# First attention of a decoder: three 512-column blocks for two batches in place of four

### What does this kernel compute?

```python
# x: 32 x 128 x 128, H = 8, LV = 12
q = (x @ Wq.T).reshape(b, t, H, S)
k = (x @ Wk.T).reshape(b, t, H, S)
v = (x @ Wv.T).reshape(b, t, H, HD)
g = -softplus(x @ Wg.T + bg)
lam = softplus((x @ Wdl.T).reshape(b, t, H, LV) + Lparam)
G = cumsum(g, axis=1)
scores = einsum('bthd,bshd->bhts', q, k) * scale
logdecay = where(t >= s, G[t] - G[s], -inf)
lamw = einsum('bthl,tsl->bhts', lam, one_hot(level(t - s)))
A = scores * exp(logdecay) * lamw
y = einsum('bhts,bshd->bthd', A, v)
out = y.reshape(b, t, H * HD) @ Wo.T + x
result = layernorm(out) * ln_g + ln_b
```

### What does the change do?

Two batches, an even one and the odd one behind it, now make three blocks ("units") in place of four. The late block of each batch (queries 64 to 127, all 128 keys) stays. The two early blocks become one: partitions 0 to 63 hold keys 0 to 63 of the even batch, partitions 64 to 127 keys 0 to 63 of the odd one, and each matmul into it becomes two of 64 columns of weights, at column positions 0 and 64 of the array. The even step handles one block, the odd step two. VectorE's product from the early block into `aT` is two operations on 64 partitions; the part of `aT` with early queries and late keys is cleared once, by GpSimd. The output matmuls, and all that follows from them, come two steps after their batch and not one, and `qT` and `v` have three buffers in place of two. The loop has one step more, and in its step 32 the outputs of the last two batches follow one another.

```diff
@@ -215,6 +215,32 @@
 HALF = NB // 2 * H1 * TB
 PAIR = G * H1
 RINGED = (0, 1, 7)
+TH = T // 2
+UNITS1 = 3 * BATCH // 2
+
+
+def units_of(b):
+
+    return (3 * (b // 2),) if b % 2 == 0 else (3 * (b // 2) + 1, 3 * (b // 2) + 2)
+
+
+def early_of(b):
+
+    return 3 * (b // 2) + 1
+
+
+def late_of(b):
+
+    return 3 * (b // 2) + 2 * (b % 2)
+
+
+def is_early(u):
+    return u % 3 == 1
+
+
+def batch_of(u):
+
+    return u // 3 * 2 + (1 if u % 3 else 0)
 
 
 def level_constants():
...
@@ -280,8 +306,8 @@
         xnT = sbuf("s1_xnT", [P, 3, GT])
         qk = sbuf("s1_qk", [P, H1, D])
         vo = sbuf("s1_vo", [P, H1, D])
-        qT = sbuf("s1_qT", [P, 2, NB, H1, TB])
-        v = sbuf("s1_v", [P, 2, H1 * D])
+        qT = sbuf("s1_qT", [P, 3, NB, H1, TB])
+        v = sbuf("s1_v", [P, 3, H1 * D])
         raw = sbuf("s1_raw", [P, G, 1 + LEVELS, H1])
         pre = sbuf("s1_pre", [P, 1 + LEVELS, G, H1])
         log = sbuf("s1_log", [P, 1 + LEVELS, G, H1])
...
@@ -367,8 +394,8 @@
 
         for step in range(FIRST, LAST):
             if 0 <= step < BATCH:
-                take("decay", step, 0)
-                take("decay", step, 1)
+                for u in units_of(step):
+                    take("decay", u)
             if 0 <= step + 1 < BATCH:
                 for part in ("q", "v"):
                     take(part, step + 1, 0)
...
@@ -521,6 +548,7 @@
             pool.wait_ge(constants_ready, 1)
             nc.gpsimd.affine_select(out=core.ident[:, :], in_=core.ident[:, :], compare_op=ALU.not_equal, fill=1.0, base=0,
                                     pattern=[[-1, P]], channel_multiplier=1).then_inc(constants_ready, 1)
+            nc.gpsimd.memset(aT[:, :, :, 0:TH], 0.0).then_inc(corner_cleared, 1)
             for step in range(FIRST, LAST):
                 if group_at(step, NORM) is not None:
                     rstd_of(group_at(step, NORM))
...
@@ -528,10 +556,10 @@
                     level_of(step + 1)
                 if group_at(step, OPERANDS) is not None:
                     operands_of(group_at(step, OPERANDS))
-                if group_at(step, G) is not None:
-                    rstd2_of(group_at(step, G))
                 if group_at(step, G + 1) is not None:
-                    add_to_x(group_at(step, G + 1))
+                    rstd2_of(group_at(step, G + 1))
+                if group_at(step, G + 2) is not None:
+                    add_to_x(group_at(step, G + 2))
                 if step == BATCH - 4:
                     following.by_gpsimd(pool, "norm")
                 if step == BATCH:
...
@@ -548,36 +576,36 @@
                                                 bias=shift[:, g % 2, n:n + 1], scale=rstd[:, g % 2, n:n + 1])
                 last.then_inc(xn_ready, 1)
 
-            def decay_of(b, j):
-                act.wait_ge(filled, place["decay", b, j] + 1)
-                if b:
-                    act.wait_ge(weight_ready, 2 * (b - 1) + j + 1)
-                nc.scalar.activation(decay[:, j, :], bank[:, ring_bank("decay", b, j), :], ACT.Relu,
+            def decay_of(u):
+                act.wait_ge(filled, place["decay", u] + 1)
+                if u >= 2:
+                    act.wait_ge(weight_ready, u - 1)
+                nc.scalar.activation(decay[:, u % 2, :], bank[:, ring_bank("decay", u), :], ACT.Relu,
                                      scale=-1.0).then_inc(drained, 1)
 
-            def exp_of(b, j):
-                act.wait_ge(drained, place["decay", b, j] + 1)
-                nc.scalar.activation(decay[:, j, :], decay[:, j, :], ACT.Exp, scale=-1.0).then_inc(decay_ready, 1)
+            def exp_of(u):
+                act.wait_ge(drained, place["decay", u] + 1)
+                nc.scalar.activation(decay[:, u % 2, :], decay[:, u % 2, :], ACT.Exp, scale=-1.0).then_inc(decay_ready, 1)
 
             def keep_q(b, c):
                 act.wait_ge(filled, place["q", b, c] + 1)
-                if b >= 2:
-                    act.wait_ge(score_done, 2 * (b - 1))
-                nc.scalar.copy(qT[:, b % 2, :, c * (H1 // 2):(c + 1) * (H1 // 2), :].rearrange("p a h b -> p h a b"),
+                if b >= 3:
+                    act.wait_ge(score_done, max(early_of(b - 3), late_of(b - 3)) + 1)
+                nc.scalar.copy(qT[:, b % 3, :, c * (H1 // 2):(c + 1) * (H1 // 2), :].rearrange("p a h b -> p h a b"),
                                bank[:, ring_bank("q", b, c), :].rearrange("p (h a b) -> p h a b", a=NB,
                                                                           b=TB)).then_inc(drained, 1)
 
             def keep_v(b, c):
                 act.wait_ge(filled, place["v", b, c] + 1)
-                if b >= 2:
-                    act.wait_ge(out_done, b - 1)
-                nc.scalar.copy(v[:, b % 2, c * 512:(c + 1) * 512],
+                if b >= 3:
+                    act.wait_ge(out_done, b - 2)
+                nc.scalar.copy(v[:, b % 3, c * 512:(c + 1) * 512],
                                bank[:, ring_bank("v", b, c), :]).then_inc(drained, 1)
 
             def keep_xnT(g):
                 act.wait_ge(filled, place["xnT", g] + 1)
                 if g >= 3:
-                    act.wait_ge(score_done, 2 * G * (g - 2))
+                    act.wait_ge(score_done, late_of(G * (g - 2) - 1) + 1)
                 nc.scalar.copy(xnT[:, g % 3, :], bank[:, ring_bank("xnT", g), :]).then_inc(drained, 1)
 
             def keep_small(g):
...
@@ -704,23 +732,33 @@
                 nc.vector.scalar_tensor_tensor(soft[:, :, :, :], pre[:, 1:, :, :], 0.0, log[:, 1:, :, :], ALU.max,
                                                ALU.add).then_inc(soft_ready, 1)
 
-            def weight_of(b, j):
-                dve.wait_ge(decay_ready, 2 * b + j + 1)
-                dve.wait_ge(level_done, 2 * b + j + 1)
-                if b:
-                    dve.wait_ge(aT_ready, 2 * (b - 1) + j + 1)
-                nc.vector.tensor_tensor(weight[:, j, :], decay[:, j, :], bank[:, LEVEL + j, :],
+            def weight_of(u):
+                dve.wait_ge(decay_ready, u + 1)
+                dve.wait_ge(level_done, u + 1)
+                if u >= 2:
+                    dve.wait_ge(aT_ready, u - 1)
+                nc.vector.tensor_tensor(weight[:, u % 2, :], decay[:, u % 2, :], bank[:, LEVEL + u % 2, :],
                                         ALU.mult).then_inc(weight_ready, 1)
 
-            def aT_of(b, j):
-                dve.wait_ge(weight_ready, 2 * b + j + 1)
-                dve.wait_ge(score_done, 2 * b + j + 1)
+            def product(b, u, into, rows, t):
+                return nc.vector.tensor_tensor(
+                    aT[into, b % 2, :, t].rearrange("p h (a b) -> p a h b", b=TB),
+                    bank[rows, SCORE + u % 2, :].rearrange("p (a h b) -> p a h b", h=H1, b=TB),
+                    weight[rows, u % 2, :].rearrange("p (a h b) -> p a h b", h=H1, b=TB), ALU.mult)
+
+            def aT_of(u):
+                b = batch_of(u)
+                dve.wait_ge(weight_ready, u + 1)
+                dve.wait_ge(score_done, u + 1)
                 if b >= 2:
                     dve.wait_ge(out_done, b - 1)
-                nc.vector.tensor_tensor(
-                    aT[:, b % 2, :, j * (T // 2):(j + 1) * (T // 2)].rearrange("p h (a b) -> p a h b", b=TB),
-                    bank[:, SCORE + j, :].rearrange("p (a h b) -> p a h b", h=H1, b=TB),
-                    weight[:, j, :].rearrange("p (a h b) -> p a h b", h=H1, b=TB), ALU.mult).then_inc(aT_ready, 1)
+                if is_early(u):
+                    if b == 1:
+                        dve.wait_ge(corner_cleared, 1)
+                    product(b - 1, u, slice(0, TH), slice(0, TH), slice(0, TH))
+                    product(b, u, slice(0, TH), slice(TH, T), slice(0, TH)).then_inc(aT_ready, 1)
+                else:
+                    product(b, u, slice(0, P), slice(0, P), slice(TH, T)).then_inc(aT_ready, 1)
 
             def y_of(b):
                 dve.wait_ge(out_done, b + 1)
...
@@ -752,15 +790,15 @@
                 last.then_inc(z_ready, 1)
 
             for step in range(FIRST, LAST):
+                if group_at(step, G + 2) is not None:
+                    z_of(group_at(step, G + 2))
+                if 0 <= step < BATCH:
+                    for u in units_of(step):
+                        weight_of(u)
+                if 2 <= step <= BATCH + 1:
+                    y_of(step - 2)
                 if group_at(step, G + 1) is not None:
-                    z_of(group_at(step, G + 1))
-                if 0 <= step < BATCH:
-                    weight_of(step, 0)
-                    weight_of(step, 1)
-                if 1 <= step <= BATCH:
-                    y_of(step - 1)
-                if group_at(step, G) is not None:
-                    moments2_of(group_at(step, G))
+                    moments2_of(group_at(step, G + 1))
                 if group_at(step, NORM) is not None:
                     moments_of(group_at(step, NORM))
```

(115 more changed lines are left out.)

### What did one profiled run look like?

How to read it: one execution, slowest core, us unless ns; L and a number is a source line. 1 busy time by engine, 2 the same in 40 slices (tenths; PEclk the granted TensorE clock), 3 DMA queues, 4 the chain that set the end, 5 groups by cost and what they waited for, 6 DMA issues and landing times.

```text
span 1540.1 us, 38336 instructions
## 1 busy us (share of the span) xinstructions
PE 1418.4 (92%) x14613; PEld 1090.2 (71%) x14613; DVE 920.5 (60%) x2386; ACT 813.5 (53%) x1558; POOL 658.5 (43%) x679
## 2 busy tenths in 40 slices
PE   6999999996999988898969998989999999998997
PEld 5776776765787766696646666667888888885865
DVE  3344444434888764542478999866666677765223
ACT  4445545453786754553436776655555555542531
POOL 3244444433134553003367877743333434443034
PEclk9999999998999987999889999999999999999999
DMA  5020330000366541136300000000000000001323
GB/s 159 17 63 8 98 111 8 12 1 6 142 238 229 188 165 54 37 104 235 111 17 9 2 3 2 1 14 2 6 6 8 11 13 7 9 12 36 103 69 87
DMA packets 97821, 92.61 MB, mean 60 GB/s; under 512 B 21869, under 2 KB 71658, under 8 KB 97386
## 3 DMA queue, kind: packets, MB, share of 16 engines
q1 hardware_dynamic: 93034, 80.71, 16.2%
q0 software_dynamic: 4608, 9.45, 1.9%
HBM read 31.92 MB, written 58.21 MB: 59 GB/s over the span
## 4 chain that ended last, share of the span: by engine, by line
PE 59%; issue 14%; POOL 11%; DVE 8%; ACT 4%; DMA 1%; another core or an unknown queue 1%; SPq 1%; DVEq 0%; POOLq 0%; ACTq 0%
PE bank L3131 6%; PE bank L3166 5%; PE bank L1538 5%; PE bank L3145 4%; PE bank L3119 4%; POOL s_p L1217 4%; PE bank L1554 4%; PE bank L3157 2%; PE bank L854 2%; PE bank L2505 2%; PE bank L2515 2%; PE bank L3795 2%; PE bank L874 2%; POOL s_level L467 2%; PE bank L827 2%
## 5 line engine op out<-in xcount | busy, mean ns | idle before, releaser
L1324 ACT COPY s_pT<-bank 77x512 f32<-77x512 f32 (+1 forms) x256 | 136.6, 583 | 89.4 <-PE bank L1538 88.2
L1538 PE MATMUL bank<-ident,s_p 128*77 128x128 f32 (+1 forms) x1024 | 148.1, 294 | 19.6 <-ACT s_p L1315 10.3
L2903 POOL TENSOR_TENSOR s_p<-s_p,s_inverse 128x616 f32<-128x616 f32 x64 | 76.9, 1221 | 205.7 <-DVE s_inverse L3046 205.7
L1538 PEld LDWEIGHTS bank<-ident,s_p 128*77 128x77 f32 (+1 forms) x1024 | 122.8, 155 | 50.5 <-ACT s_p L1315 28.7
L1217 POOL TENSOR_TENSOR s_p<-s_p,s_peak 128x1024 f32<-128x1024 f32 x64 | 120.2, 1898 | 31.2 <-DVE s_peak L1408 31.2
L1315 ACT ACTIVATE s_p<-s_p 128x616 f32<-128x616 f32 (+1 forms) x128 | 111.0, 888 | 30.9 <-POOL s_p L1217 26.5
L3030 DVE TENSOR_REDUCE s_peak<-bank 128x8 f32<-128x616 f32 x64 | 50.8, 794 | 97.2 <-PE bank L3145 95.8
L720 DVE TENSOR_TENSOR s_aT<-bank,s_weight 128x512 f32<-128x512 f32 x64 | 44.3, 692 | 98.7 <-PE bank L864 82.3
L3131 PE MATMUL bank<-pos_bias,s_ctx 128*32 128x128 f32 x3072 | 90.9, 274 | 1.9 <-ACT s_kT L2941 1.7
L2961 ACT ACTIVATE s_p<-s_p 128x616 f32<-128x616 f32 x64 | 46.8, 731 | 83.8 <-DVE s_p L3034 83.8
L1394 DVE TENSOR_TENSOR s_p<-bank,pos_bias 128x1024 f32<-128x1024 f32 x64 | 77.7, 1218 | 20.5 <-PE bank L1527 20.5
(11 more groups left out here) (364 smaller groups left out, 3484.8 us busy)
## 6 DMA issues: line engine op xcount, KB each, us to landing
sorted_tokens<-s_zero SPq DMA_DIRECT2D x4, 5632.0 KB
sorted_tokens<-s_zero SPq DMA_DIRECT2D x8, 2560.0 KB, 13.5
routed_tokens<-s_routed SPq DMA_DIRECT2D x24, 256.0 KB, 2.4
s_tokens<-sorted_tokens SPq DMA_DIRECT2D x48, 64.0 KB, 1.8
s_rows<-sorted_tokens SPq DMA_DIRECT2D x48, 64.0 KB, 1.8
x_all<-x SPq DMA_DIRECT2D x8, 256.0 KB, 3.1
w_s_gateup<-s_gateup SPq DMA_DIRECT2D x1, 2048.0 KB
out<-x_all SPq DMA_DIRECT2D x8, 256.0 KB
```

What stands on the lines that cost most here:

```text
L1324: nc.scalar.copy(pT[0:keys, b % 2, 4 * q:4 * q + 4, :].rearrange("m h t -> m (h t)"), bank[0:keys, flip_bank("p", b, q), :]).then_inc(drai ...
L1538: last = nc.tensor.transpose(bank[0:keys, into, j * T:(j + 1) * T], p[:, b % 2, 4 * q + j, :], core.ident[:, :])
L2903: nc.gpsimd.tensor_tensor(part, part, inverse[:, b % 2, heads].unsqueeze(2).to_broadcast([P, HU, M]), ALU.mult).then_inc(share_ready, 1)
```

### How long did it take before?

| what | value |
|---|---|
| median of the runs | 1537.49 us (1533.96 to 1541.12) |
| the profiled execution | 1541.92 us |
| its span in the trace | 1540.1 us |
| granted TensorE clock, mean | 0.968 |
| TensorE busy | 1418.4 us (92%) |
| VectorE busy | 920.5 us (60%) |
| ScalarE busy | 813.5 us (53%) |
| GpSimd busy | 658.5 us (43%) |

### What did the forecast say?

The prediction took TensorE to set the pace: 1.8 us gained per pair, 29 us for sixteen, less 4.5 us of costs, about 24.5 us, giving 1513 us, 8 times in 10 between 1503 and 1529 us.

### What happened to the run time?

Change in run time: -0.38%.

The changed kernel takes 1533.37 us (median of 12 runs, 1527.93 to 1537.38) against 1539.2 us for the kernel before (12 runs, 1533.96 to 1546.81); the ratio is 0.9962, with a 95% interval of 0.9945 to 0.9978. It is faster by 0.4%, about 5.8 us, where 24.5 us were forecast, in a range of 1503 to 1529 us.

What follows compares the result with a forecast made beforehand.

Steps and rivals of the forecast that it cites:

- the decay: TensorE's decay logarithm products: even step now one, odd step three, a gain of 0.1 us at most per pair.
- the level products: On TensorE, per pair of batches: 32 records fall to the time of 24, a gain of 0.99 us.
- the scores: On TensorE, per pair: one 512-column product of four falls away, counted as 0.7 us.
- the end of the stage: Two output products one behind the other, with a VectorE addition between, cost about 2.5 us.
- its start: Clearing the corner on GpSimd falls into the start and costs up to 1 us.
- GpSimd's chain: GpSimd's level operation behind every fourth step's norm chain lands close to TensorE's need; 1 us taken off.
- the main risk: On TensorE, 64-column halves do not overlap, each costing a full-width matmul: 1543 us; chance of slower 0.07.
- the saved relu, exp and weight operations: On VectorE, ScalarE and GpSimd, each about half idle: removing a quarter of these is worth nothing by itself.

### Why was the prediction wrong?

1. **The main cause.** Two batches now share one early block (queries 0 to 63), each with products of 64 columns of weights. That made the early decay product a different tile shape (64 rows x 64 columns) from the late one (queries 64 to 127; 64 x 128), and the two stopped running at the same time. Before, the two decay products of a step stood on different rows of the array and took 1.06 us together. In the changed kernel's odd step the early ones take 1.00 us and the late one then 1.06 us, 2.06 in all, and the even step's lone product still takes 1.06. That is 1.00 us lost for each pair of batches, 16 us, most of the 1.3 us a pair that the halves gained elsewhere. Shown by three runs: with the late product of the odd step in halves too, all four of one shape, that step's decay took 1.01 us and the kernel 1514.44 us, not 1533.37; with the same split in the even step alone, where the product has no neighbour, its decay took 1.00 us against 1.06 and the kernel 1531.03 us; and the kernel before, with only one of its two decay products in halves, took 2.06 us for decay and 1567.93 us for the whole, against 1537.76.

2. **The step that failed.** The prediction put the decay at "a gain of 0.1 us at most" for a pair, because products on separate rows already overlapped, and took it that three would overlap as two had. It looked at the rows that each product occupies and not at its shape. The traces have a loss of 1.00 us: this one term was off by 1.1 us a pair, 17.6 us, where the forecast gain (24.5 us) exceeded the measured one (5.8 us) by 18.7 us. The errors of the other terms are not small, but they nearly cancel: the level products, the scores and the rest of a step gave 6 us less than forecast, while the end of the stage, its start and GpSimd's chain, charged at 4.5 us, came out as a gain of about 1.3 us (point 5 below). With one shape the argument does hold: 1.06 + 1.01 = 2.07 us for a pair against 2.12.

3. **That halves of one shape overlap was right**, and it was the question the prediction had taken for the main risk. Sixteen 64-column level records and eight full ones took 2.01 us where twice eight full ones had taken 1.89, so the second early block cost 0.12 us and not 0.95. In a run with all level products in halves, 32 records took 1.90 us against 1.89 for 16 full ones.

4. **Level products and scores were sized a little high**: 0.99 and 0.7 us a pair forecast, 0.78 and 0.61 measured, and the outputs, queries and values, which the forecast left alone, take 0.1 us more (10.7 us against 10.6). Much of what is missing is the change of shape. Besides the mixed decay, the changed kernel has three more changes in a pair: from halves to full width inside the odd step's level products, and to halves and back for its scores. Where the shape changes, the next weight load starts only about where the products ahead of it end: behind products of 512 columns TensorE's loader stood idle 0.76 to 0.81 us before such a load, against 0.24 us before a load of the same shape. In the kernel before, with one level block in halves, two more changes a step cost 0.32 us and 10.8 us in all; with both blocks in halves, one more change cost 0.11 us and about 3.4 us. How the changed kernel's 0.3 us a pair divide among its three changes was not measured by itself. The Trainium skill, page "TensorEngine Tiling (Array Packing)", section "Key Properties", says that changing the tiling mode, and not just the tile, drains TensorE; its section "Available Configurations" lists 64x64 and 64x128 as two of the tiling configurations. The traces agree, both in the small price (0.11 us for one change, 0.32 us for two) and in the large one: early and late decay, 64x64 and 64x128, took 2.06 us one behind the other.

5. **The outputs two steps behind their batch cost nothing, and gained a little.** The forecast charged 2.5 us for two output products in a row at the end. But one of the two is no added work: it left the step of the second batch, which became 1.79 us shorter in the kernel before with these later outputs alone (8.48 us against 10.27). That kernel's end, from the last level products to the last output, became 2.5 us longer, so only 0.7 us are a cost, of which 0.48 us are TensorE's wait for VectorE's addition between the two. The forecast charged 1 us more for GpSimd's level operation, which follows a norm in every fourth step. There the later outputs gained time: in the kernel before TensorE waits for it five times, 1.6 us in all between 40 and 340 us, and neither the changed kernel nor the one with the later outputs alone has such a wait in that window; in the latter the five steps are 2.0 us shorter together. In the kernel before, VectorE works on the second norm of one group of batches (1.3 us from 199.86 us) directly ahead of the first norm of another, for which GpSimd waits; with the later outputs it does so in another step. With the later outputs alone the kernel took 1534.98 us, ratio 0.9996 (0.9971 to 1.0021), so the runs cannot tell the net 1.2 us of its trace from nothing. Clearing the corner, charged at up to 1 us, left no trace: TensorE's last wait of the start ends at 22.22 us in the changed kernel and at 21.97 before, but at 21.46 in the one with the odd step's late decay in halves, which clears the corner too.

6. **That the saved relu, exp and weight operations are worth nothing by themselves fits the trace.** ScalarE is busy 12 us less over the kernel (801.3 against 813.5), while TensorE was busy 310.00 of the 310 us between 36 and 346 us. No run took these operations away alone.

Added up from the traces: 16 x 0.29 = 4.6 us from the shared blocks and 2.0 us from the waits for GpSimd, less 0.7 us for the two outputs in a row, is 5.9 us. In the traces the last output product of the changed kernel ends 5.9 us earlier (356.52 us against 362.46), and the medians differ by 5.8 us. The 2.0 and the 0.7 us are those of the kernel with the later outputs alone. So about a third of a small gain comes from a part of the change that the forecast had charged as a cost.

### What carries over to other kernels?

Write the tile shape (rows x columns) beside every matmul in order: in these traces neighbours of one shape on separate rows or columns ran together, and a neighbour of another shape started only about where the one ahead ended. Before narrowing a product, see whom it overlaps with now, and narrow the neighbour as well; here one more split, more instructions and no less work, turned 0.4% into 1.7%. Keep products of one shape together in the order: one more change cost 0.11 us and two cost 0.32 us in a step even where nothing had overlapped. And when work moves to the end of a stage, ask where it left: only what was added is a cost.

### What did the runs show of the hardware that was not expected?

- An FP32 product (two records) with 64 rows and 128 columns of weights over 512 columns of data takes 1.06 us alone, as long as two of them on separate rows. With 64 x 64 weights, two side by side take 1.00 us and four in the four quarters 1.01 us.
- Decay products of two shapes, 64 x 64 on rows 0 to 63 and 64 x 128 on rows 64 to 127, took 2.06 us where one shape took 1.06. The price of the mix is the whole duration of what stops overlapping (1.00 us), about nine times that of one change of shape (0.11 us).
- Changes of shape didn't all cost the same: from full to half width and back within the level and output products cost 0.32 us, the way back alone 0.11 us. TensorE counts as busy all the while (310.00 of 310 us in the changed kernel), so its busy share hides them.
